# Gating the last wave of tokens from expert tile 2 instead of 11, with VectorE's chains in parts, and projecting while the filter is computed

### What does this kernel compute?

```python
# x: (128, 3, 224, 224); 16 x 16 patches -> 196 tokens an image, 768 numbers each; embedding 192
h = patchify(x) @ L0_tok_W_proj.T + L0_tok_b_proj          # (128, 196, 192)
h = concatenate([cls_tok, h], axis=1)                      # (128, 197, 192)
k = implicit_filter(L=197, w1, b1, w2, b2, w3, b3, freq, deltas_abs)   # (197, 192), small network with sin and exp
n = layernorm(h)
h = h + irfft(rfft(n, 394) * rfft(k, 394) / 394)[:197] + n * bias      # a causal convolution over the tokens
n = layernorm(h)
top = argmax(n @ Wg + bg)                                  # one of 4 experts for each token
y = gelu(n @ W1[e] + b1[e]) @ W2[e] + b2[e]                # for every e: 192 -> 768 -> 192
h = h + y[top]
```

### What does the change do?

- Stage a: the image chunks are loaded without waiting for the constants. The filter network no longer precedes the projection: its four matmuls stand at the ends of the first four half rows, in a spare part of the accumulator's banks, and VectorE's and ScalarE's steps of it between the chunks. The expert weights are split into halves in rows 2 and 3 instead of 1 and 2.
- Stage c: the third wave's statistics move from tiles 0 to 7 into the gating of wave two, its scales too. The first tile list is made after wave two's first normalisation. Units are gated from tile 2, the choice is made from tile 22 and the sends start at tile 26. VectorE's choice, destinations and tile lists are cut into parts, spread over several tiles; it also normalises one of a unit's two columns, which ScalarE did. The count of tiles and the padding come after the destinations.
- TensorE's tiles are all written out; the expert's number is carried from tile to tile instead of read again in a loop.

The diff, cut:

```diff
 WF = 2 * W1F + W2F
 SEND_FIRST = 8
 
-STAT_TILES = 8
-UNIT_TILE = 11
+UNIT_TILE = 2
 UNITS = (WAVES[2] + 1) // 2
 HOT_TILE = UNIT_TILE + (UNITS + 1) // 2
-SEND_TILE = HOT_TILE + 2
+SEND_TILE = HOT_TILE + 4
+LIST_PARTS = 2 * E + 3
+LIST_TILES = (2, HOT_TILE + 8)
...
         @block.sync
         def _(sp):
+            sp.dma_start(ident[:, :], ident_d).then_inc(proj_in, 16)
             for k in range(KC):
-                if k == 0:
-
-                    sp.wait_ge(consts_in, 16 * 7)
                 sp.dma_start(xr[:, k, :], x_chunks[:, k // 2, k % 2, :]).then_inc(chunk_in[k], 16)
                 if k == 0:
-                    sp.dma_start(ident[:, :], ident_d).then_inc(proj_in, 16)
                     sp.dma_start(wp_raw, wprojT.rearrange("(k p) e -> p k e", p=P)).then_inc(proj_in, 16)
                     sp.dma_start(bp[:, :], b_proj.partition_broadcast(P)).then_inc(proj_in, 16)
...
-            act.wait_ge(consts_in, 16 * 7)
-            for n in range(2):
-                act.wait_ge(f_dve, 7 * n + 8)
-                act.activation(hid, ang, ACT.Sin).then_inc(f_act, 1)
-            act.wait_ge(f_dve, 16)
...
+            def filter_part(q):
+
+                for n in range(2):
+                    if q == SIN_AT[n]:
+                        act.wait_ge(f_dve, 6 * n + 8)
+                        act.activation(hid, ang, ACT.Sin).then_inc(f_act, 1)
+                if q == DECAY_AT:
+                    for h in range(2):
+                        act.activation(decay[:, h, :], t_s, ACT.Exp, scale=f3[:, 6 + h:7 + h]).then_inc(f_act, 1)
+
...
+                wait(act, half_acc, len(OUT) * (q - 1))
+                act.activation(xh[:, n % 2, :], tp[n % 2][:, 0:HT], ACT.Copy).then_inc(high, 1)
+
+            def order(n, gy, q):
+
+                act.wait_ge(chunk_in[n % KC], 16 * (gy + 1))
+                wait(act, turned, q - 1)
+                dst, src = patches(n, 0)
+                act.activation(dst, src, ACT.Copy).then_inc(ordered[0], 1)
+
+            order(0, 0, 0)
+            order(1, 0, 1)
             act.dma_start(w_raw[:, 0:W1F].rearrange("p (e h) -> p e h", e=E),
                           w1[:, 0:P, :].rearrange("e c h -> c e h")).then_inc(wraw_in, 16)
...
-                dst, src = patches(n, 0)
-                act.activation(dst, src, ACT.Copy).then_inc(ordered[0], 1)
-
-            order(0, 0, 0)
-            order(1, 0, 1)
-            for n in range(2 * KC):
-                high_part(n, n)
-                order((n + 2) % (2 * KC), (n + 2) // (2 * KC), n + 2)
+            for q in range(2 * KC * FILTER_ROWS):
+                high_part(q % (2 * KC), q)
+                order((q + 2) % (2 * KC), (q + 2) // (2 * KC), q + 2)
+                filter_part(q)
             act.wait_ge(wraw_in, 64)
             for g0, g1 in (SPLIT_ROWS, (SPLIT_ROWS[1], G - 1)):
                 with act.Fori(g0, g1) as gy:
...
+            def filter_layer(q):
+
+                if q == KC - 1:
+                    pe.wait_ge(consts_in, 16 * 7)
+                    pe.matmul(f_ps[0:FO, :], fw1_s, z_s, start=False, stop=True, skip_group_check=True).then_inc(f_mm, 1)
+                elif q == 2 * KC - 1:
+                    pe.wait_ge(f_act, 1)
+                    pe.matmul(f_ps[0:FO, :], fw2_s, hid, start=False, stop=True, skip_group_check=True).then_inc(f_mm, 1)
+                elif q == 3 * KC - 1:
+                    pe.wait_ge(f_act, 4)
+                    pe.matmul(f_ps[0:96, :], fw3_s[:, 0:96], hid, start=False, stop=True,
+                              skip_group_check=True).then_inc(f_mm, 1)
+                elif q == 4 * KC - 1:
+                    pe.matmul(f_ps[0:96, :], fw3_s[:, 96:D], hid, start=False, stop=True,
+                              skip_group_check=True).then_inc(f_mm, 1)
+
             pe.wait_ge(proj_in, 16 * 3)
...
                     if i + 1 in [i1 for _, i1 in OUT]:
                         mm.then_inc(half_acc, 1)
 
...
+            for q in range(2 * KC * FILTER_ROWS):
+                turn((q + 1) % (2 * KC), q + 1)
+                project(q % (2 * KC), q, q // KC)
+            for n in range(2 * KC):
+                q = 2 * KC * FILTER_ROWS + n
+                turn((n + 1) % (2 * KC), q + 1)
+                project(n, q, q // KC)
+            with pe.Fori(FILTER_ROWS + 1, G - 1) as gy:
                 for n in range(2 * KC):
...
+
+            def filter_angle(n, part):
+
+                if part == 0:
+                    dve.wait_ge(f_mm, n + 1)
+                    ins = dve.tensor_scalar(ang, f_ps[0:FO, :], fc[:, n:n + 1], fc[:, 2:3], ALU.add, ALU.mult)
+                    ins.then_inc(f_taken, 1)
+                    dve.wait_ge(f_taken, n + 1)
...
+            def filter_taps(h):
                 dve.wait_ge(f_mm, 3 + h)
-                dve.wait_ge(f_act, 3 + h)
-                dve.scalar_tensor_tensor(kp[:, h, P - 1:PADDED], tp[0][0:96, 512 * h:512 * h + L], f3[:, h:h + 1],
-                                         decay[:, h, :], ALU.add, ALU.mult).then_inc(f_dve, 1)
-                nd[0] += 1
-            dve.wait_ge(f_dve, nd[0])
...
+            def filter_end(hn):
+
+                if hn < 2:
+                    filter_angle(hn, 0)
+                else:
+                    filter_taps(hn - 2)
+                if hn == 3:
+                    f_step(dve.tensor_scalar(kp[:, :, P - 1:PADDED], kp[:, :, P - 1:PADDED], 1.0 / (2 * L), None,
+                                             ALU.mult))
+                    f_step(dve.tensor_tensor(kp[:, :, P - 1], kp[:, :, P - 1], f3[:, 4:6], ALU.add))
...
                     if piece is not None:
                         split_low(piece + KC - 1)
                     low_part(half * KC + KC, q0 + KC)
+                if isinstance(hn, int) and hn < 4:
+                    dve.wait_ge(half_acc, len(OUT) * KC * (hn + 1))
+                    filter_end(hn)
                 tokens_out(hn, 1 + HALF * hn, (1, 2))
...
+                    pool.dma_start(kpad.rearrange("(h p) l -> p h l", h=2), kp).then_inc(kpad_out, 16)
+            for n in range(KC, 2 * KC):
+                order(n, FILTER_ROWS, 2 * KC * FILTER_ROWS + n)
+            with pool.Fori(FILTER_ROWS + 1, G) as gy:
                 for n in range(2 * KC):
...
+            def tally(w):
+
+                down = -0.5 + 0.5 / TS
                 step(dve.tensor_tensor(count[:, :], count[:, :], tot[:, :], ALU.add))
-                down = -0.5 + 0.5 / TS
-                step(dve.tensor_scalar(tiles[:, :], count[:, :], 1.0 / TS, (TS - 1.0) / TS + down if last else down,
+                step(dve.tensor_scalar(tiles[:, :], count[:, :], 1.0 / TS, (TS - 1.0) / TS + down if w == 2 else down,
                                        ALU.mult, ALU.add))
                 step(dve.tensor_scalar(tiles[:, :], tiles[:, :], MAGIC, None, ALU.add))
                 step(dve.tensor_scalar(tiles[:, :], tiles[:, :], MAGIC, None, ALU.subtract))
-                if last:
...
+            def tile_list(w, part):
+
+                if part == 0:
+                    step(dve.tensor_tensor(fresh[:, :], tiles[:, :], tiles_before[:, :], ALU.subtract))
+                    if w:
+                        step(dve.tensor_copy(jump[:, 0:1], shift[:, E - 1:E]))
...
-                dve.wait_ge(ready[w], 1)
+                    if part % 2 == 0:
+                        step(dve.tensor_scalar(tilet[:, :], tileno[:, :], at_, by, ALU.is_ge, ALU.mult))
+                        step(dve.tensor_tensor(tilep[:, :], tilep[:, :], tilet[:, :], ALU.add))
+                    else:
+                        step(dve.tensor_scalar(tilet[:, :], tileno[:, :], at_, 1.0 if e else 1.0 - E, ALU.is_ge, ALU.mult))
+                        step(dve.tensor_tensor(tilee[:, :], tilee[:, :], tilet[:, :], ALU.add))
+                if part == LIST_PARTS - 1:
+                    step(dve.tensor_copy(places[w][:, :], tilep[:, 0:READY_TILES[w]]))
+                    dve.tensor_copy(experts[w][:, :], tilee[:, 0:READY_TILES[w]]).then_inc(ready[w], 1)
+                    dve.wait_ge(ready[w], 1)
 
             def normalise(g, s):
                 wait(dve, g_turn, g - 1)
...
-            choose(0)
             for e in range(E):
                 step(dve.memset(region[:, e:e + 1], float(e * REGION)))
                 step(dve.memset(region_tiles[:, e:e + 1], float(e * (REGION // TS))))
             step(dve.memset(count[:, :], 0.0))
             step(dve.memset(tiles[:, :], 0.0))
-            destinations(0)
+            dve.wait_ge(g_logit, GROUPS[0])
+            for part in range(E + 1):
+                choose(0, part)
+            for part in range(5):
+                destinations(0, part)
             stats(1, AHEAD * GROUPS[0], WAVES[1])
             variance(1)
+            tally(0)
             step(dve.tensor_scalar(tileno[:, :], tileno[:, :], 1.0 / TS, None, ALU.mult))
             step(dve.tensor_copy(tilep[:, :], tileno[:, :]))
             step(dve.memset(tilee[:, :], 0.0))
```

(185 more changed lines are left out.)

147 lines of the change are left out of this document (59 added, 88 removed).

### Where does the old version spend its time?

The page is one execution under the profiler, slowest core; times in us unless marked ns, Lnnn a source line. Parts: engine busy times, 40 slices in busy tenths (PEclk is TensorE's granted clock), DMA queues, the critical chain, the costliest instruction groups (busy, mean ns, idle before and its releaser), DMA issues. The chain is left out here.

```text
span 1561.0 us, 45691 instructions
## 1 busy us (share of the span) xinstructions
PE 1373.2 (88%) x14198; PEld 1294.6 (83%) x14199; DVE 1134.1 (73%) x2374; ACT 855.8 (55%) x1627; POOL 596.9 (38%) x659
## 2 busy tenths in 40 slices
PE   5899999999978999428587999978998799999996
PEld 4889999999978999317476999967987689999995
DVE  3697777777776555886698777777866577777774
ACT  3565555555542333428456788744654466666563
POOL 1111122221224554247477632226777432323333
PEclk9999999999998999655799999989999899999998
DMA  8558346446503443212432221112332211111110
GB/s 274 212 206 328 141 174 225 166 144 220 200 21 105 133 125 114 97 36 80 140 100 93 87 69 53 53 40 92 108 99 91 78 57 57 58 56 58 54 57 21
DMA packets 79324, 176.52 MB, mean 113 GB/s; under 512 B 11564, under 2 KB 60190, under 8 KB 78574
## 3 DMA queue, kind: packets, MB, share of 16 engines
q1 hardware_dynamic: 54786, 123.78, 24.3%
q0 software_dynamic: 19648, 40.12, 7.4%
q10 hardware_dynamic: 4780, 11.20, 2.2%
HBM read 129.46 MB, written 46.28 MB: 113 GB/s over the span
## 5 line engine op out<-in xcount | busy, mean ns | idle before, releaser
L1271 PE MATMUL cps<-w2s,H 128*128 x3672 | 410.4, 249 | 47.6 <-DVE H L1013 42.7
L1255 PE MATMUL cps<-H,w1s 128*128 128x256 f16 x3060 | 441.4, 276 | 3.2 <-DVE H L1013 3.0
L1142 ACT ACTIVATE H<-cps,b1s 128x256 f32<-128x256 f32 x612 | 288.7, 472 | 250.8 <-PE cps L1255 232.5
L1271 PEld LDWEIGHTS cps<-w2s,H 128*128 128x128 f16 x3672 | 323.5, 99 | 72.5 <-issue 56.5
L1363 POOL DMA_INDIRECT out<-H x204 | 212.1, 1040 | 381.3 <-issue 370.7
L1255 PEld LDWEIGHTS cps<-H,w1s 128*128 x3060 | 292.5, 99 | 31.5 <-issue 5.8
L284 PE MATMUL acc<-wp,xh 128*128 128x192 f16 x1176 | 291.7, 248 | 9.7 <-DVE xl L366 9.6
L286 PE MATMUL acc<-wp,xh 128*128 128x192 f16 x1176 | 291.1, 248 | 0.0
L287 PE MATMUL acc<-wp,xl 128*128 128x192 f16 x1176 | 291.0, 247 | 0.0
L219 ACT ACTIVATE xh<-tp 128x896 f16<-128x896 f32 x168 | 154.1, 917 | 186.9 <-PE tp L271 177.4
L366 DVE TENSOR_TENSOR xl<-tp,xh 128x896 f16<-128x896 f32 x168 | 183.0, 1089 | 83.4 <-ACT xh L219 83.3
(11 more groups left out here) (187 smaller groups left out, 1982.2 us busy)
## 6 DMA issues: line engine op xcount, KB each, us to landing
xr<-x SPq DMA_DIRECT2D x84, 896.0 KB, 4.5
H<-rows SPq DMA_DIRECT2D x102, 196.0 KB
skew<-kpad SPq DMA_DIRECT2D x48, 394.0 KB, 3.4
wsplit<-H ACTq DMA_DIRECT2D x1, 5376.0 KB, 14.8
out<-H POOLq DMA_INDIRECT x204, 2.3
rows<-H,dest POOLq DMA_INDIRECT x197, 2.5
w1s<-wsplit SPq DMA_DIRECT2D x2, 1536.0 KB, 9.5
H<-w ACTq DMA_DIRECT2D x1, 2304.0 KB, 42.3
```

The costliest lines, as they stand in the source:

```text
L1142: act.activation(gel[:, b, :], ps[:, b % 3, 0:TS], ACT.Gelu, bias=b1s[:, bass.ds(NB * ex + b, 1)], scale=1 / WSCALE).then_inc(gel_done, 1)
L1255: mm = pe.matmul(o, w1s[:, h, bass.ds(ex * HID + part * W1F + b * P, P)], mov, start=(n == 0), stop=(n == 4))
L1271: mm = pe.matmul(o, g[:, s, b, t], w2s[:, h, bass.ds(ex * (NB * D) + b * D, D)], start=(b == 0 and j == 0 and n == 0), stop=(b == NB - 1 a ...
```

### What were the times without the change?

| | |
|---|---|
| median of 3 | 1562.21 us (1561.53 to 1563.31) |
| the profiled execution: its time, its span | 1562.86 us, 1561.0 us |
| TensorE busy | 1373.2 us (88%), mean granted clock 0.938 |
| VectorE busy | 1134.1 us (73%) |
| ScalarE busy | 855.8 us (55%) |
| GpSimd busy | 596.9 us (38%) |
| GpSimd, send of 128 rows (rows<-H) | 197 times, 1016 ns each, 80.3 us idle just before them |
| GpSimd, store of 128 rows (out<-H) | 204 times, 1040 ns each, 381.3 us idle just before them |

### Did it help?

Change in run time: -5.3%.

| | before | after |
|---|---|---|
| median (four runs each, side by side) | 1561.87 us | 1478.78 us (1478.6 to 1479.12) |
| ratio, 95% interval | | 0.9468 (0.9453 to 0.9483) |

A forecast was written before the change was run, and what follows sets the result against it. The prediction took TensorE to bound the tiles where nothing holds it, with gains where it stands idle. Its terms, 11 + 17 + 17 + 5 + 5 - 5 = 50 us saved, gave 1512 us, between 1494 and 1534.

The forecast's parts named there:

- The start: Stage a, chunks loaded and projected at once: projection 9 us sooner, 5 us stop gone, filter matmuls cost 3; 11 us saved.
- The chains: Around 1020 to 1080 and 840 to 860 us: VectorE's choice and lists in parts mostly fit its free time; 17 us saved.
- The sends: From 1160 to 1220 us: sends over 26 tiles instead of 19, three a tile; 17 us saved, some 5 of lowered clock.
- Written-out tiles: TensorE's last 46 tiles written out: about 5 us saved.
- The load on VectorE: Tiles 2 to 12: two units, two normalisations and a list's part, about 8 us in a tile of 8; 5 us lost.
- The second wave's gating: 77 statistics more on VectorE, but tile 0 waits for GpSimd's sends: about nothing lost.
- The strongest case against: Chain parts lengthen tiles 2 to 30 by over 2 us each, second wave's gating by 10: 1575 us; slower given 0.03.

### Why was the prediction wrong: its gain was two fifths too low, with the stops priced too low and the first tiles overlooked?

The forecast was 50 us saved and 1512 us; 83 were saved, and 1478.78 us is outside its range of 1494 to 1534. Faster was forecast and came.

**Main cause.** TensorE set the pace of the 102 expert tiles and was stopped in them again and again: by VectorE, which in the first tiles had the third wave's statistics on top of its share, more work than fits TensorE's time for a tile, and which later did whole chains of small operations between its shares of two tiles; and by GpSimd, on which sends and stores crowded. The change removes nearly all stops: TensorE's idle time in the tiles went from 60.9 to 5.5 us. Its busy time for the same matmuls went down by another 20.6 us, of which about 13.5 are matmuls that no longer run at half clock. Together that is 76 of the 83 us. Undone alone, the chains in parts are worth 28 us (1507.4 us with whole chains) and the earlier start of the sends 26 us (1506.72 us with it at tile 33).

Step by step:

| step | forecast | undoing it cost |
|---|---|---|
| projecting at once | 11 us | 12 us |
| VectorE's chains in parts | 17 us | 28 us |
| third wave's sends from tile 26, with the lowered clock | 17 + 5 us | 26 us |
| TensorE's tiles written out | 5 us | 10 us |
| statistics in the gating and units from tile 2 | -5 us | 10 us up to tile 30 |

The last row comes from a kernel with choice and sends late as well, read up to tile 30 only: 15.5 us lost in the tiles, less 5 gained in the gating. The rows add up to 86 us; single undoings need not add up to the whole.

- *The start.* A gain of 11 us: the projection begins 9 us sooner, a stop of 5 us at 56 us goes, and the filter's matmuls cost 3. With the whole stage as before the kernel took 1489.53 us, 12 us more. The sum is right, and the stop too: the lead over that kernel grows from 5.5 to 10.8 us across it. The other two terms are right only in their difference, which is luck: the first projection matmul starts 5.7 us sooner (18.3 instead of 24.0 us), and the filter's matmuls take next to nothing off that lead.
- *The chains.* This step failed in how the stops were priced: TensorE's idle time in windows around them, 17 us at the third wave's chains and 8.5 at a tile list, less a third for what would remain, 17 us in all. Whole chains brought 28 us back, with VectorE's work the same to 1%. Less remained than the third, 8.5 us, that was taken off: TensorE is idle 2.8 us in the 49 us around the choice in parts. And the slow matmuls at a stop were left out: in the kernel before, 17.9 us of matmuls ran at half clock at these stops, which cost 9 us. The 5 us that the forecast allowed for the clock were for the sends alone, where 8.6 us of such matmuls cost 4.3. The Trainium skill, TensorE: Matmul & The Clock Gate, "HAM oscillation — how this bites in real kernels", counts throttled time x (1 - 1.2/2.4) on top of the wait itself; for the 42.5 us that the kernel before spent in its tiles at the lower of the two levels, 1.2 GHz, that makes 21 us, an estimate by the page's rule, where the trace shows 14, as only 28.2 us of them held matmuls.
- *The sends.* Four sends and two stores a tile were said to be too many for GpSimd. Right: with the sends from tile 33 again, VectorE waited 31.1 us for the stores' transfers, and tile 56 stopped TensorE for 10.4 us. The size, 22 us, was a little low against 26.
- *Written-out tiles.* 5 us were forecast for the last 46 tiles, without a working; with the loop back the kernel took 1489.91 us, 10 us more. In the tiles TensorE was idle 4.0 us more and busy 6.0 us more (708.5 us against 702.5).
- *The load on VectorE.* This step had the wrong sign, and with 15 us it missed by the most. About 8 us of VectorE's work in a tile of 8, with units, were said to cost 5 us. VectorE has 7.2 us of work there in a tile of 7.8 (it is busy 37.3 of 40 us), and TensorE's matmuls run without a gap. And the relief was overlooked: in the kernel before TensorE is idle 11.2 of the 78 us from 762 to 840, in the tiles with statistics, and no term of the forecast took that back. With the statistics put back there VectorE had 8.2 us of work a tile, TensorE needed 6.7 and was idle 10.2 of 60 us.
- *The second wave's gating.* It was said that tile 0 waits for GpSimd's sends, so that the statistics cost nothing there. They cost about 5 us: without them tile 0's first gelu came at 747.2 instead of 752.5 us.
- *The strongest case against.* Every tile from 2 to 30 longer by 2 us, 1575 us. It needed VectorE to have more work in a tile than TensorE; with 7.2 us against 7.8 it had less.

### What carries over to other kernels?

Do not read an engine that feeds the bottleneck by its busy share. Read it by its work per tile against the bottleneck's time per tile: with 8.2 us against 6.7 TensorE lost 17% of its time (10.2 of 60 us), with 7.2 against 7.8 nothing, though VectorE was busy 96 and 93%. And read it by its longest stretch of other work between two deliveries: with whole chains VectorE was busy only 79% of 67 us, and TensorE was idle 16.4 of them. Price a stop of TensorE at its idle time plus half of the matmul time at half clock that comes with it, and compare slow stretches with the pace of the fastest tiles, 6.7 us here, where the first tiles of the kernel before took 8.0 to 8.2. The Trainium skill, Perfetto Trace Analysis, "Optimization Strategy", advises to find the gaps of the limiting engine and what blocks it there; the trace agrees, as 55 of the 76 us saved in the tiles were such gaps. The other 21 were not gaps but longer busy time, about 13.5 of them slow matmuls at half clock.

### What did the runs show of the hardware that was not expected?

- The granted clock stays at 1.00 from 760 us to the last slice, through about 700 us of tiles, with no stop of TensorE over 1.4 us. With whole chains it was at half for about 7 us at each of the stops of 5.7, 7.7 and 6.3 us, and it went down while TensorE still stood: at 951 us in a stop that ended at 954.3. Shorter stops went either way: after one of 2.0 us (the same chain parts, all at their tile's end) the clock was at half for 3.4 us, after one of 2.5 us (sends from tile 33, at 1142 us) it stayed at 1.00.
- A loop of TensorE's instructions in place of written-out ones lets 1022 matmuls through in 100 us instead of 1051, with the same operands and no other engine in the way.
- GpSimd's indirect transfers of 128 rows show about 1.0 us each, but go out 1.3 us apart at best: no two starts are under 1.28 us apart in any trace here, and from 1060 to 1100 us there are 31 in the 40 us (30.86 us busy) both with the sends from tile 26 and with the sends from tile 33. Five a tile need about 6.5 us (5 x 40 / 31) and fit TensorE's 6.7. With 79 sends in 19 tiles and two stores a tile it is 6.2 a tile, 8.0 us, and TensorE does 392 matmuls in that window instead of 422. So GpSimd, 77% busy by its records, was already at its limit.
